# Batch-by-batch second loop with an attention pipelined over experts, and the next convolution inside the scan's preparation

### What is the reference?

```python
h = tok(x)                                    # 8 taps, dilated
h = h + scan(layernorm(h))                    # layer 0 "attention"
sx = layernorm(h) @ hl_w + hl_b               # the input of the next step, for all batches
# layer 0 feed-forward: NE=4 experts, NH=4 heads of 16, causal softmax over the tokens
q = sx_head @ wq[head, e]; k = sx_head @ wk[head]; v = sx_head @ wv[head]
out[e] = softmax(4 * q @ k.T + causal_mask) @ v      # (the factor is held in k)
gs = softmax(out_of_all_experts @ gate_w + gate_b)
mixed = sum_e(out[e] * gs[e])
hn = layernorm(mixed + resid)          # resid: sx of batch n for head n (reads all batches)
... two small matmuls, layernorm, softmax gate ...; h = h + ...
# layer 1 attention: linear attention with 8 heads, then an MLP
q = softmax(xm @ Wq, -1); k = softmax(xm @ Wk, over tokens); v = xm @ Wv
fx = (q @ (k.T @ v)) @ Wo + bo + layernorm(h)
h = h + gelu(layernorm(fx) @ W1 + b1) @ W2 + b2 + fx
```

### Which lines change?

First loop: the convolution of the first batch stands before the loop, and that of batch b+1 is put into the scan's preparation of batch b: the turning of the input ahead of the scan's first projection, the copies of the shifted pairs on VectorE (all eight; ScalarE made two of them before) after the norm, the 24 tap products after the projections of dt, B and C, and the sum with the bias after the split of u. Its buffers move from `FB` to `SCB`, its PSUM banks from 0-3 and 4-7 to 3-5 and 6.

Second loop: no weaving, no yields, no `pace` matmuls; each batch runs f0 and then a1 with all PSUM banks (`ffn0_*`, `attn1_*`), with fills of TensorE and loads of ScalarE's tables by hand as in the old unpartnered programs and other loops. The stacking of Q and K has two pairs of banks for the three heads that ScalarE copies (one pair before). The attention becomes a pipeline: maxima of expert 0 first; then, for each expert, its nine groups of transposed scores, exponentials and values, with the score units of the next expert in between (`AHEAD`). Scores go to three single banks, one head each, so VectorE reduces 124x372 at most at a time instead of 124x2x372; the transposed scores have two pairs of banks, the outputs one bank. The maxima of each expert are placed by a DMA of their own.

```diff
+    f0_high=5, f0_maxima=4, f0_mplaced=192, f0_mrow=4, f0_parts=5, f0_probs_used=36, ...
         def scan0_pe(pe):
-            A = chan("a0_proj", singles(0, 4))
-            pe_fill(pe, 3.1)
+            A = chan("a0_proj", singles(0, 3))
+            for_next(conv_turn_pe, pe)
+            pe_fill(pe, 2.2)
             pe_turn(pe, A, xn, D, "a0_normed")
...
             for n in ("a0_dt", "a0_B", "a0_C"):
                 pe_project(pe, A, P(n), A0["u"], 128)
+            for_next(conv_taps_pe, pe)
...
         def scan0_dve(dve):
             dve_norm(dve, of_batch(h_all), xn[:, :, :], T, D, 1e-5, "a0").then_inc(S("a0_normed"), 1)
+            for_next(conv_pairs_dve, dve)
             dve.wait_ge(S("a0_u"), past("a0_u") + 1)
             dve_split(dve, A0["u"][:, :], [z[:, :] for z in Hb], F[9][:, :]).then_inc(S("a0_split"), 1)
+            for_next(conv_out_dve, dve)
             dve.wait_ge(S("a0_BC"), past("a0_BC") + 1)
...
+        UNITS = [(i, kc) for i in range(TB) for kc in range(1 + (i >= CT))]
+        GROUPS = [(c, j) for c in range(2) for j in range(CT * c + CT)]
+        AHEAD = (1, 2, 1, 1, 2, 1, 1, 0, 0)
+        def units_beside(g):
+            return UNITS[sum(AHEAD[:g]):sum(AHEAD[:g + 1])]
+        def experts_attend_pe(pe):
...
+            SA, SB, OC = chan("f0_score", singles(4, 7)), chan("f0_scoreT", pairs(0, 4)), chan("f0_o", singles(7, 8))
...
+            for i, kc in UNITS:
+                for n in range(NH):
+                    score(0, i, kc, n)
+            pe_fill(pe, 2.2)
+            maxima_rows(0)
+            pe_fill(pe, 4.0)
+            obank, exps = None, 0
+            for e in range(E0):
+                pe.wait_ge(S("f0_mplaced"), past("f0_mplaced") + 48 * (e + 1))
+                for k, (c, j) in enumerate(GROUPS):
+                    beside = units_beside(k) if e + 1 < E0 else []
+                    score_turned(e, c, j, 0)
+                    for i, kc in beside:
+                        for n in range(2):
+                            score(e + 1, i, kc, n)
+                    score_turned(e, c, j, 1)
+                    done = SB.n_put
+                    for i, kc in beside:
+                        for n in range(2, NH):
+                            score(e + 1, i, kc, n)
+                    if k == 7 and e + 1 < E0:
+                        maxima_rows(e + 1)
+                    if 9 * e + k > 0:
+                        obank = values(9 * e + k - 1, exps, obank)
+                    exps = done
+            values(9 * E0 - 1, exps, obank)
...
+            def reduce(e, i, kc, n):
+                wd = min(CH, P0 * (i + 1) - kc * CH)
+                ps, w = SA.get()
+                dve.wait_ge(SA.full, w)
+                dve.tensor_reduce(mx[:, e, n:n + 1, kc, i], ps[0:P0, 0:wd], AX.X, ALU.max).then_inc(SA.free, 1)
...
-            for turn in range(TURNS):
-                at, to = (natural if turn == 0 else front), (natural if turn == NIT else back)
-                turn_of(turn, f0_dve(dve, at), chain(m0_dve(dve, to), a1_dve(dve, to)))
-                part_over(dve, 1, None, turn, TURNS)
+            for it in batches():
+                ffn0_dve(dve, it)
+                attn1_dve(dve)
+                part_over(dve, 1)
```

More of the change, by code:

```diff
@@ L199, in past @@
             return batch[0] * PER_BATCH.get(name, 1)
[L201 to L213, removed]
         def batches():
@@ L251, in audio_tower @@
         SCB = sb("SCB", [128, 8 * LB])
+        xP = [SCB[:, 2 * LB + k * XW:2 * LB + (k + 1) * XW] for k in range(4)]
+        xT = SCB[:, 2 * LB + 4 * XW:2 * LB + 5 * XW + TAPS[-1] - TAPS[-2]]
         RA, RB, RS, RC = ([SCB[:, (2 * r + i) * LB:(2 * r + i + 1) * LB] for i in range(2)] for r in range(4))
+        otok = SCB[0:P0, 0:T * 256].rearrange("p (t n) -> p t n", n=256)
         otok2 = SCB[0:P0, T * 256:T * 512].rearrange("p (t n) -> p t n", n=256)
@@ L255, in audio_tower @@
         O0 = [SCB[:, (4 + e) * LB:(5 + e) * LB] for e in range(E0)]
[L256 to L263, removed]
+        ok0, gk0 = (FB[0:P0, 7 * W + i * T * 256:7 * W + (i + 1) * T * 256].rearrange("p (t n) -> p t n", n=256)
+                    for i in range(2))
         vtok = sb("vtok", [P0, T, 128])
@@ L303, in audio_tower @@
         ksm = sb("ksm", [64, 8])
+        kvs, kvs2 = (F[12][:, 64 * i:64 * i + 64].rearrange("p (t r) -> p t r", t=2) for i in range(2))
+        Mh, kxm = F[12][0:32, 128:192], F[12][0:32, 192:448]
         wrq, wrk = F[11][0:64, 0:128], F[11][0:64, 128:256]
@@ L565, in conv_dve, with for_next @@
             dve.drain()
+        def for_next(stage, engine):
+            if batch[0] + 1 < NIT:
+                batch[0] += 1
+                stage(engine)
+                batch[0] -= 1
         A0 = dict(xT=F[0], u=F[1], sz=F[2], dt=F[3], Bm=F[4], Cm=F[5], t=F[6], a=F[7], y=F[8])
         def scan0_pe(pe):
-            A = chan("a0_proj", singles(0, 4))
-            pe_fill(pe, 3.1)
+            A = chan("a0_proj", singles(0, 3))
+            for_next(conv_turn_pe, pe)
+            pe_fill(pe, 2.2)
             pe_turn(pe, A, xn, D, "a0_normed")
@@ L764, in audio_tower, with pe_stack @@
         STACK_OF = [(0, 2, 3), (1,)]
[L766 to L777, removed]
+        def pe_stack(pe, tag, nt, project):
+            SP = [chan(f"{tag}_stack0", pairs(4, 8)), chan(f"{tag}_stack1", pairs(2, 4))]
             project(0)
-            yield at(5.4)
             project(1)
             for s in range(nt):
+                if s + 2 < nt:
+                    project(s + 2)
+                pe.wait_ge(S(f"{tag}_parts"), past(f"{tag}_parts") + s + 1)
                 for n in range(NH):
[L783 to L786, removed]
                     C = SP[n == STACK_OF[1][0]]
@@ L800, in pe_stack, with stack_copy @@
                     ins.then_inc(C.full, 1)
-        def stack_copy(eng, copy, tag, s, i, n):
+        def stack_copy(eng, copy, tag, s, i):
             C = chan(f"{tag}_stack{i}", None)
[L805 to L832, removed]
@@ new lines, in stack_copy, with act_stack @@
+            for n in STACK_OF[i]:
+                dst = K6[0:96, n, :] if s == 0 else Q6[0:96, (s - 1) * NH + n, :]
+                ps, w = C.get()
+                eng.wait_ge(C.full, w)
+                copy(dst.rearrange("p (c n) -> p c n", c=2), ps[0:96, :, 0:CH]).then_inc(C.free, 1)
+        def act_stack(act, tag, nt, fill):
+            for s in range(nt + 1):
+                if s < nt:
+                    if s >= 2:
+                        act.wait_ge(S(f"{tag}_parts"), past(f"{tag}_parts") + s - 1)
+                    fill(s)
+                    if s >= 2:
+                        for i in range(2):
+                            act.wait_ge(chan(f"{tag}_stack{i}", None).full, len(STACK_OF[i]) * (batch[0] * nt + s - 1))
+                    act.activation(part_h[s % 2][:, :], part_x(tag, s), ACT.Identity).then_inc(S(f"{tag}_high"), 1)
+                if s >= 1:
+                    stack_copy(act, lambda o, i: act.activation(o, i, ACT.Identity), tag, s - 1, 0)
@@ L858, in dve_stack, with attend_pe @@
                 if s >= 1:
[L859 to L860 removed]
+                    stack_copy(dve, dve.tensor_copy, tag, s - 1, 1)
             dve.drain().then_inc(S(f"{tag}_stacked"), 1)
[L863 to L866 removed]
+        def attend_pe(pe, tag, ne):
             for i in range(2):
@@ L894, in attend_pe @@
-            yield at(MAXIMA)
+                for i in range(TB):
+                    for kc in range(1 + (i >= CT)):
+                        wd = min(CH, P0 * (i + 1) - kc * CH)
+                        diag = i // CT == kc
+                        for p in range(2):
+                            ps, w = SA.put()
+                            if w > 0:
+                                pe.wait_ge(SA.free, w)
+                            for m in range(2):
+                                n = 2 * p + m
+                                ins = pe.matmul(ps[0:P0, m, 0:wd], Q6[0:96, e * NH + n, tcols(i)],
+                                                K6[0:96, n, kc * CH:kc * CH + wd], start=True, stop=True)
+                                if diag:
+                                    ins = pe.matmul(ps[0:P0, m, wd - P0:wd], identb[0:P0, 0:P0], maskqk[:, :],
+                                                    start=False, stop=True, skip_group_check=True)
+                            ins.then_inc(SA.full, 1)
@@ new lines, in experts_attend_sp, with experts_attend_act, maxima_rows @@
+        def experts_attend_sp(sp):
+            for e in range(E0):
+                sp.wait_ge(S("f0_mrow"), past("f0_mrow") + e + 1)
+                for i in range(3):
+                    sp.dma_start(Q6[96 + i:97 + i, NH * e:NH * e + NH, :],
+                                 MR[NH * i:NH * i + NH, :]).then_inc(S("f0_mplaced"), 16)
+        def experts_attend_act(act):
+            SB = chan("f0_scoreT", None)
+            def maxima_rows(e):
+                ps, w = SB.get()
+                act.wait_ge(SB.full, w)
```

(140 more changed lines are left out.)

636 lines of the change are left out of this document (232 added, 404 removed).

### What does the profiler show before the change?

How to read it: one execution, slowest core, us unless ns; L and a number is a source line. 1 busy time by engine, 2 the same in 40 slices (tenths; PEclk the granted TensorE clock), 3 DMA queues, 4 the chain that set the end, 5 groups by cost and what they waited for, 6 DMA issues and landing times.

```text
span 3367.1 us, 53899 instructions
## 1 busy us (share of the span) xinstructions
PE 2888.5 (86%) x22181; PEld 1906.2 (57%) x22181; DVE 1921.5 (57%) x3352; ACT 1140.4 (34%) x1769; POOL 598.5 (18%) x383
## 2 busy tenths in 40 slices
PE   7888788888887888589989988998999888797888
PEld 4555354554554646466467557645854565574656
DVE  5656672754735824444456355435534867859586
ACT  3333315334254252132032113202311646445453
POOL 3334500000000000000500230050004322305041
PEclk9999858687786898789989998898989999989999
DMA  3000000000000000100000000000000000000000
GB/s 134 6 6 1 1 2 1 1 2 1 1 2 1 1 2 1 48 4 1 0 1 1 1 1 2 1 1 1 1 1 1 1 1 3 1 4 1 4 1 3
DMA packets 11086, 20.73 MB, mean 6 GB/s; under 512 B 9449, under 2 KB 9689, under 8 KB 9945
## 3 DMA queue, kind: packets, MB, share of 16 engines
q1 hardware_dynamic: 10840, 17.29, 1.4%
HBM read 16.17 MB, written 0.76 MB: 5 GB/s over the span
## 4 chain that ended last, share of the span: by engine, by line
PE 49%; DVE 23%; DVEq 8%; issue 6%; ACT 4%; POOL 2%; DMA 2%; PEldq 2%; ACTq 1%; PEld 1%; POOLq 1%; SPq 0%
PE psum L406 9%; PE psum L2017 5%; PE psum L2018 5%; DVEq L2302 4%; PE psum L426 4%; DVE mx L986 4%; DVE SCB L2303 4%; PE psum L941 3%; PE psum L926 3%; PE psum L445 3%; PE psum L884 2%; PE psum L1650 2%; DMA FB<-MR 1%; PE psum L417 1%; PE psum L798 1%
## 5 line engine op out<-in xcount | busy, mean ns | idle before, releaser
L406 PE MATMUL psum<-identb 128*128 128x128 bf16 x9457 | 631.9, 235 | 44.7 <-DVEq L2258 14.4
L406 PEld LDWEIGHTS psum<-identb 128*128 128x128 bf16 x9457 | 610.1, 107 | 82.0 <-issue 39.0
L2080 POOL TENSOR_TENSOR FB<-FB 124x2048 f32<-124x2048 f32 (+4 forms) x60 | 111.6, 1860 | 1972.2 <-DVEq L2066 1965.3
L2243 POOL TENSOR_TENSOR SCB<-SCB,FB 128x744 f32<-128x744 f32 x128 | 226.3, 1768 | 498.5 <-DVE SCB L2303 471.0
L986 DVE TENSOR_REDUCE mx<-psum 124x2 f32<-124x248 f32 (+2 forms) x360 | 252.6, 753 | 42.3 <-PE psum L891 25.6
L973 ACT ACTIVATE SCB<-psum 124x744 f32<-124x744 f32 x360 | 215.9, 651 | 129.3 <-PE psum L929 107.5
L392 ACT ACT_TABLE_LOAD x85 | 109.1, 1283 | 398.2 <-DVEq L2388 293.6
L884 PE MATMUL psum<-FB 96*124 96x124 bf16 (+2 forms) x720 | 200.2, 361 | 50.5 <-DVE mx L986 40.8
L2303 DVE TENSOR_TENSOR_SCAN SCB<-SCB,psum 128x743 f32<-128x743 f32 x128 | 217.8, 1701 | 10.4 <-issue 0.9
L926 PE MATMUL psum<-FB 99*124 99x372 bf16 x720 | 163.2, 312 | 61.6 <-DMA FB<-MR 51.2
L2150 PE MATMUL psum<-SCB,weights 128*128 128x372 f32 x512 | 184.5, 482 | 16.0 <-POOL SCB L2243 16.0
(11 more groups left out here) (441 smaller groups left out, 5048.8 us busy)
## 6 DMA issues: line engine op xcount, KB each, us to landing
weights<-pack_dram SPq DMA_DIRECT2D x3, 1497.0 KB, 17.8
tree_w<-selectors_dram SPq DMA_DIRECT2D x1, 2048.0 KB, 10.7
tree_w<-w2s_dram SPq DMA_DIRECT2D x1, 2048.0 KB
tree_w<-w2s_dram SPq DMA_DIRECT2D x1, 2032.0 KB
tree_w<-ups_dram SPq DMA_DIRECT2D x1, 1920.0 KB, 11.4
vtok<-x_dram SPq DMA_DIRECT2D x8, 186.0 KB
tree_w<-selectors_dram SPq DMA_DIRECT2D x1, 960.0 KB, 6.3
weights<-pack_dram SPq DMA_DIRECT2D x1, 790.0 KB, 4.3
```

Of the source, the lines that this page charges most:

```text
L406: pe.matmul(PS[:, bank, 384:512], identb[:, :], identb[:, :], start=True, stop=True)
L2243: pool.tensor_tensor(RC[k % 2], RS[k % 2], CS[k % 2], ALU.mult).then_inc(S(f"a3{dn}_read"), 1)
```

### How long did it take before?

| | |
|---|---|
| median of 3 runs | 3357.63 us (3351.43 to 3373.26) |
| profiled execution, its own time | 3369.0 us |
| span of its trace | 3367.1 us |
| mean granted TensorE clock | 0.888 |
| TensorE busy (share of span) | 2888.5 us (86%) |
| VectorE busy | 1921.5 us (57%) |
| ScalarE busy | 1140.4 us (34%) |
| GpSimd busy | 598.5 us (18%) |
| first loop, second batch to its last (start of its convolution to the next) | 298 to 395.95 us in the trace |
| second loop | 398 to about 1355 us in the trace |

### What was predicted before the run?

It took a woven turn as a chain of hand-overs with no engine full. From 3358 us, 41 more in the second loop and 20 less in the first gave 3379; it predicted 3378 us, range 3320 to 3430.

### Did it help?

Slower: a run takes 1.7% more time than it did.

The changed kernel takes 3421.39 us (median of 4 runs, 3417.95 to 3433.39) against 3365.45 us for the kernel before beside it (3351.43 to 3373.30, 4 runs): ratio 1.0171, 95% interval 1.0142 to 1.0200, slower by 56 us. The profiled execution took 3422.68 us, its span is 3420.9 us.

The account below looks back on a forecast made before the run.

Parts of the forecast that it names:

- Weaving saves about 34 us a pair, 106 us in all: Second loop: running four batches one after the other, without weaving, would take 1062 us, 106 more than now.
- A pipelined expert takes 23 to 25 us: Second loop's attention: with three pipelined experts at about 24 us, maxima, placing and exponentials take 110 us against 120.5.
- Halved tiles make the reductions dearer: Second loop's attention: VectorE's reductions of maxima rise from 13.1 to about 14.5 us an expert.
- The stacking saves about 4 us, the rest of a batch 1 or 2: Second loop: double-buffered stacking saves perhaps 4 of 43 us, the rest 1 or 2; a batch takes about 249 us.
- The convolution saves some 20 us, about 7 in each of three batches: First loop: of 13.3 us convolution path per batch, 5.41 us of tap products remain; three batches save about 7 each.
- The other loops stay: Loops after the second: no change in time, so nothing was added to the sum for them.
- The strongest way to the other side: Whole kernel about 3295 us if PE and VectorE overlap cleanly and convolution hides wholly; faster by over 1% given 0.15.

### Why was the prediction right in its direction and short in its size?

**The main cause.** The kernel became slower by 56 us because the second loop gave up running the attention of one batch beside the rest of another. With the weaving alone taken out of the kernel before, the second loop went from 966.7 to 1073.6 us, 107 more, and the kernel from 3363 to 3466 us (one run). The new form, a pipeline over experts with a double-buffered stacking, gives about half of that back: a batch takes about 253 us instead of 266.5, and the second loop, with a wait for a load taken out of it, 1023.9 us, which is 50 less than 1073.6. The first loop, with the hidden convolution, is 14 us shorter. That makes 107 - 50 - 14 = 43 us.

The other 11 or so of the 54 us between the two traced spans lie around that load of weights, whose wait of about 30 us moved from the third loop into the second. With the load cut in two the wait is gone, and the second loop of the changed kernel is 34 us shorter, the third loop of the kernel before 44. By that the move should have gained some 10 us, but the third loop became only 21.6 us shorter: with the wait in neither kernel, the changed kernel's third loop is 20.6 us longer than that of before (1125.1 against 1104.5). Some 14 of these lie in two batches of 304 us at a mean granted clock of 0.91 and 0.92, which took 297.0 at 0.95 in the kernel before with the same cut. In all five traces of the changed kernel and its variants the second to fourth batch there take 303.6 to 304.1 us, in the three of the kernel before and its variants 296 to 304. The diff also rewrites the helpers of this loop's attention; whether that is the reason no run tells, so this part stays open. In the timed runs taking the wait out of both kernels left their ratio where it was.

Against the prediction, point by point. It said 3378 us, in a range up to 3430, and more likely slower than faster; the measured 3421 us lies near the upper end. It added 20 us where the traces show 54. Of the 34 missing, 16 are the batches of the second loop, 6 the first loop, and 12 what was left of the moved wait and the third loop.

1. *Weaving saves about 34 us a pair, 106 us in all.* Right: 107 us measured.
2. *A pipelined expert takes 23 to 25 us.* This is the term that was mis-sized. The first of a batch had 24.2 us, at clock 1.00; the next two had 29.0 and 27.4 at 0.82 and 0.88. The step that failed was to count the placing of each expert's maxima only as a wait, within the estimate. The bare wait of 2.1 us let TensorE fall to 1.2 GHz, and it ran so for about 10 us of the next expert. With spare matmuls put into the wait the clock stayed at 1.00, the experts were 24.5 to 25.5 us, each batch after the first 245 to 252 us where the forecast had 249, and the kernel took 3384 us instead of 3421. With three of the four placings left out altogether an expert took 21.5 us and the kernel 3349 us. So the placing cost about 37 us by the clock (30 of them in the traced second loop) and some 35 more by the wait and the steps around it (36 in the second loop). That a wait for a DMA can return TensorE to half clock is also what the Trainium skill says (page "TensorE: Matmul & The Clock Gate", section "HAM oscillation — how this bites in real kernels"), and the trace agrees: clock 0.82 with the wait bare, 1.00 with it filled. The waits of the page's example are longer than the 2.1 us that were enough here.
3. *Halved tiles make the reductions dearer.* Right: a reduction of 124x372 elements took 538 ns, more than half of the 925 ns of 124x744, and all reductions of the four experts came to 57.8 us, 14.5 an expert as forecast. But the reductions did not bound the expert: with the placings gone it took 21.5 us with VectorE busy for 16.2.
4. *The stacking saves about 4 us, the rest of a batch 1 or 2.* The stacking took about 38 us instead of 43; the rest took 95 us instead of 102.5. The rest gained some 5 us more than was put down for it, which by luck hid most of the miss of point 2: in the second batch the attention after the stacking took 117 us, not 110, but the whole batch 251, not 249 (253 is the mean of three). What made the rest shorter was not tried.
5. *The convolution saves some 20 us, about 7 in each of three batches.* The three batches did save that and more (6.5, 7.3 and 11.1 us), but the first batch, which the sum left out, became 10.7 us longer, so the first loop ended only 14 us earlier. In that batch TensorE waited 14.8 us for the input of the second batch, and VectorE 8.9 us behind it. The forecast also had the tap products stay on the path because they stand ahead of the products that feed the scan. They did cost path, but by another way: VectorE waits 6.6 us for them before its sum with the bias and begins its next step 3.6 us after ScalarE's input for it was ready (229.16 against 225.60 us). From the barrier to VectorE's first product of the scan it is 26.7 us with the next convolution inside (208.6 to 235.4) and 21.4 in the last batch, which has none (295.9 to 317.3). That the difference is as long as the taps, 5.3 us, is chance: 1.8 of it come earlier, ahead of the scan's first projection.
6. *The other loops stay.* Wrong for the third. The diff also moved the load of the tree weights from the head of the third loop to the head of the second, and the prediction passed over it. In both kernels the first placing behind that load landed only after it, and TensorE waited for the placing: 34.6 us in the third loop before, 25.7 us in the second after. With the load cut so that the wait is gone, the kernel before took 3324 us and the changed one 3384: the ratio of the two is 1.018, where it was 1.017, so this wait is not why the change lost. The profile before showed it, as 33 us in which every engine is idle, outside the stretch that the prediction looked at.

The strongest way to the other side named a pipelined expert of 19 us, a stacking of 37 us and a convolution that hides wholly. The stacking came near it (38 us); the expert did not get below 21.5 us even without the placings, and the convolution did not hide wholly.

### What carries over to other kernels?

A pipeline gives back less than planned if it has a short bare wait on TensorE inside its loop: count the half clock after the wait as well, and look at the clock column of each turn, not only at the first. Here, work from another batch filled the engines better (107 us) than the pipeline inside one batch as it was built (50 us). The pipeline's placings made much of the difference: with three of four left out, and less the 27 us of the load's wait, its second loop would be about 964 us, an estimate from 991.2, level with the woven 966.7. When work of the next step is moved into the present one, its input has to be there one step earlier; look at the first step, where it is still on its way. And when a diff moves a load, look at what stands behind it in the same queue, and at holes that the old place already had.

### What did the runs show of the hardware that was not expected?

- A load of 127 rows of 16 KB ran at mostly 26 to 28 GB/s with a DMA share of 0.06 to 0.07, one engine's part of sixteen, for about 75 us, after 128 rows had gone at over 300 GB/s (2.1 MB in some 6 us); cut into 112 and 15 rows, the whole was over in some 20 us. The Trainium skill has this (page "DMA: Bandwidth & Descriptors", section "Why a DMA increments its semaphore by 16 and not by 1"): the number of engines is the largest divisor of the row count up to 16, so 127 rows get one. The trace agrees.
- Three DMAs of 5.8 KB, asked for from the same queue 56 us after that load, landed only when it had ended (27.3 us instead of 1.75). That descriptors on one engine are taken in the order of its ring is in the same page of the Trainium skill, section "Queues, rings and completion order"; the trace agrees.
- 2.1 us without a matmul, after a wait of 1.1 us shortly before, cost TensorE its clock for some 10 us: the eight value products of a tile took 1.47 us instead of 0.83. With the 2.1 us filled by spare matmuls and the 1.1 us left bare, the granted clock stayed at 1.00.
